# A cap on scatters in flight and smaller, later expert-weight loads in an attention and mixture-of-experts kernel

### What does this kernel compute?

```python
x = L0_attn_x
mod = (_silu(L0_c) @ L0_wmod).reshape(L0_c.shape[0], 6, 1, -1)
sa, ca, ga, sb, cb, gb = (mod[:, 0], mod[:, 1], mod[:, 2], mod[:, 3], mod[:, 4], mod[:, 5])
...
h = _layernorm(x, axis=-1) * (1 + ca) + sa
x = x + ga * _L0_attn_ref(h, ...)      # rope, causal softmax, 16 heads of 16
h = _layernorm(x, axis=-1) * (1 + cb) + sb
x = x + gb * _L0_ffn_ref(h, ...)

# inside _L0_ffn_ref: T = 1024 tokens, E = 64, C = 128, K = 8
logits = x @ router_weight.T
topw, topi = jax.lax.top_k(jax.nn.softmax(logits, axis=-1), K)
topw = topw / jnp.sum(topw, axis=-1, keepdims=True)
flat_e = topi.reshape(-1)
pos = ...                              # rank of each pick within its expert
xe = jnp.zeros((E, C, H), x.dtype).at[flat_e, pos].set(x_rep, mode='drop')
gu = jnp.einsum('ech,ehf->ecf', xe, gate_up_proj)
g, u = jnp.split(gu, 2, axis=-1)
ye = jnp.einsum('eci,eih->ech', _silu(g) * u, down_proj)
y = ...                                # gathered back, weighted by topw, summed over K
```

### What does the change do?

The scatters count on two semaphores in turn instead of one. In the first three batches each scatter, from the third on, is issued only after the scatter two before it has landed; the last batch is issued freely as before. The waits for all scatters wait for both semaphores. The first 32 experts' weights are loaded in eight pieces of four experts instead of four of eight, and the pieces wait for points in the attention: the end of attention of batch 1, its residual and its router product, the same three points of batch 2, and the first two of batch 3. The loads of the other 32 experts are unchanged.

```diff
--- before.py
+++ after.py
@@ -248,7 +248,7 @@
         v_slot = sem("slots_ready")
         g_sent = sem("rows_moved")
         g_free = sem("rows_free")
-        g_scat = sem("rows_scattered")
+        g_scat = [sem(f"rows_scattered{n}") for n in range(2)]
         g_rcol = sem("router_columns")
         xe_ld = [sem(f"slot_rows_loaded{j}") for j in range(NXE)]
         v_meta = sem("meta_copied")
@@ -360,13 +360,21 @@
             for a in range(NACC):
                 sp.dma_start(sums[a].rearrange("(n p) h -> p n h", p=P),
                              zero_row[:, None, 0:H].broadcast_to([P, ACCROWS // P, H])).then_inc(s_fill, 16)
-            for e0 in range(0, EARLY, GRP):
-                load_experts(e0, GRP, s_ew)
+            for n in range(EARLY // 4):
+                round_, step = 1 + n // 3, n % 3
+                if step == 0:
+                    sp.wait_ge(p_pv, 4 * round_ + 4)
+                elif step == 1:
+                    sp.wait_ge(v_x2, round_ + 1)
+                else:
+                    sp.wait_ge(p_log, round_ + 1)
+                load_experts(4 * n, 4, s_ew)
 
             sp.wait_ge(v_slot, B * TPB)
             load_experts(EARLY, GRP, s_lw[0])
 
-            sp.wait_ge(g_scat, 16 * K * B * TPB)
+            for n in range(2):
+                sp.wait_ge(g_scat[n], 8 * K * B * TPB)
 
             def load_slots(i, j, first):
                 e = GRP * i + j
@@ -460,14 +468,18 @@
                 for t in range(TPB):
                     pool.wait_ge(v_slot, TPB * b + t + 1)
                     for k in range(K):
+                        issued = K * (TPB * b + t) + k
+                        if 1 < issued < K * TPB * (B - 1):
+                            pool.wait_ge(g_scat[k % 2], 16 * (issued // 2))
                         pool.indirect_dma_start(
                             slot_rows, bass.IndirectOffsetOnAxis(ap=idx[:, t, k:k + 1], axis=0),
-                            src[:, t, :], None, bounds_check=SLOTS - 1, oob_is_err=False).then_inc(g_scat, 16)
+                            src[:, t, :], None, bounds_check=SLOTS - 1, oob_is_err=False).then_inc(g_scat[k % 2], 16)
 
 
             for b in range(B):
                 scatter(b)
-                pool.wait_ge(g_scat, 16 * K * (b + 1) * TPB)
+                for n in range(2):
+                    pool.wait_ge(g_scat[n], 8 * K * (b + 1) * TPB)
             router_columns(EARLY, E)
 
             def add_expert(e):
@@ -903,10 +915,11 @@
 
 
             pe.wait_ge(v_slot, TPB * B)
-            pe.wait_ge(g_scat, 16 * K * B * TPB)
+            for n in range(2):
+                pe.wait_ge(g_scat[n], 8 * K * B * TPB)
             keep_warm(7)
             pe.wait_ge(g_rcol, HC)
-            pe.wait_ge(s_ew, 16 * 3 * EARLY // GRP)
+            pe.wait_ge(s_ew, 16 * 3 * EARLY // 4)
 
             def expert_steps(i, j, first, last_):
                 s = GRP * i + j
```

### What does the profiler show before the change?

How to read it: one execution, slowest core, us unless ns; L and a number is a source line. 1 busy time by engine, 2 the same in 40 slices (tenths; PEclk the granted TensorE clock), 3 DMA queues, 4 the chain that set the end, 5 groups by cost and what they waited for, 6 DMA issues and landing times.

```text
span 400.8 us, 6790 instructions
## 1 busy us (share of the span) xinstructions
PE 282.2 (70%) x1825; PEld 188.9 (47%) x1825; DVE 208.3 (52%) x602; ACT 142.6 (36%) x408; POOL 176.9 (44%) x167
## 2 busy tenths in 40 slices
PE   8798999992699815989238610998789889997100
PEld 3344575561455504556114210777677677775000
DVE  3487887980279611772003620346565665565167
ACT  3144483180421623314121110455555456554000
POOL 5500000077300772005730176087888888888600
PEclk9899999998699955969655555899999999999555
DMA  5930999999990121001210057999999999876793
GB/s 170 350 103 2 289 333 348 383 254 325 314 225 8 67 100 49 2 0 46 101 66 0 11 171 219 246 286 224 233 214 236 210 207 156 141 109 76 153 333 108
DMA packets 67550, 68.78 MB, mean 172 GB/s; under 512 B 5489, under 2 KB 64166, under 8 KB 67528
## 3 DMA queue, kind: packets, MB, share of 16 engines
q1 hardware_dynamic: 55240, 52.09, 44.5%
q0 software_dynamic: 12288, 16.42, 21.8%
HBM read 37.77 MB, written 31.21 MB: 172 GB/s over the span
## 4 chain that ended last, share of the span: by engine, by line
PE 36%; DMA 17%; issue 13%; DVE 11%; another core or an unknown queue 9%; ACT 6%; POOL 5%; SPq 1%; DVEq 0%; POOLq 0%; ACTq 0%
DMA sum<-stage 15%; PE bank L659 6%; PE bank L700 6%; POOL slot_rows L463 3%; PE bank L806 3%; PE bank L776 2%; PE bank L733 2%; POOL sum L478 2%; DVE stage L1250 2%; PE bank L774 2%; ACT arena L525 2%; PE bank L760 2%; DMA arena<-sum 2%; DVE arena L1266 2%
## 5 line engine op out<-in xcount | busy, mean ns | idle before, releaser
L478 POOL DMA_INDIRECT sum<-stage x64 | 98.7, 1543 | 29.4 <-issue 14.1
L1250 DVE TENSOR_SCALAR stage<-bank,stage 128x256 f32<-128x256 f32 x64 | 34.7, 543 | 41.2 <-DMA sum<-stage 39.5
L463 POOL DMA_INDIRECT slot_rows<-stage x48 | 48.6, 1013 | 15.5 <-issue 15.5
L455 POOL COPY stage<-slot_idx 128x16 uint32<-128x16 uint32 x3 | 0.6, 196 | 119.6 <-DMA sum<-zero_row 62.8
L927 PE MATMUL bank<-arena,stage 128*128 (+1 forms) x256 | 53.2, 330 | 0.0
L659 PE MATMUL bank<-onesb 128*128 128x512 bf16 x105 | 33.3, 463 | 17.7 <-DMA slot_rows<-rows,slot_idx 16.6
L941 PE MATMUL bank<-arena,stage 96*128 (+1 forms) x128 | 42.3, 412 | 0.8 <-DVE stage L1250 0.8
L927 PEld LDWEIGHTS bank<-arena,stage 128*128 128x128 f32 x256 | 40.4, 191 | 1.1 <-ACT stage L625 0.4
L625 ACT ACTIVATE stage<-bank 128x256 f32<-128x256 f32 x64 | 24.5, 383 | 41.7 <-PE bank L918 28.7
L525 ACT ACTIVATE arena<-bank 128x512 f32<-128x512 f32 x48 | 27.0, 598 | 26.0 <-remote 17.5
L760 PE MATMUL bank<-arena 128*32 128x256 f32 (+1 forms) x256 | 16.9, 380 | 25.1 <-issue 21.6
(11 more groups left out here) (142 smaller groups left out, 503.7 us busy)
## 6 DMA issues: line engine op xcount, KB each, us to landing
slot_rows<-zero_row SPq DMA_DIRECT2D x8, 1040.0 KB, 13.8
stage<-slot_rows SPq DMA_DIRECT2D x64, 130.0 KB
arena<-in_gate_up SPq DMA_DIRECT2D x10, 768.0 KB
sum<-zero_row SPq DMA_DIRECT2D x4, 1152.0 KB, 12.2
arena<-in_gate_up SPq DMA_DIRECT2D x24, 192.0 KB
arena<-sum SPq DMA_DIRECT2D x16, 256.0 KB, 5.4
arena<-in_down SPq DMA_DIRECT2D x5, 768.0 KB
arena<-in_down SPq DMA_DIRECT2D x12, 192.0 KB
```

The source lines that it names most:

```text
L463: pool.indirect_dma_start(slot_rows, bass.IndirectOffsetOnAxis(ap=idx[:, t, k:k + 1], axis=0), src[:, t, :], None, bounds_check=SLOTS - 1, ...
L478: pool.indirect_dma_start(sums[a], bass.IndirectOffsetOnAxis(ap=meta[:, j, 2:3].bitcast(U32), axis=0), ye[:, j % NACC, :], None, bounds_ch ...
L1250: V.tensor_scalar(ye[:, q % NACC, :], bank[6 + q % 2][:, 0:H], gatew[:, q:q + 1], meta[:, q, 1:2], ALU.mult, ALU.mult).then_inc(v_ye, 1)
```

### How fast was the old version?

| what | value |
|---|---|
| median of 3 runs | 403.71 us (399.14 to 405.45) |
| the profiled execution's own time | 402.67 us |
| its span | 400.8 us |
| mean granted TensorE clock | 0.839 |
| PE busy | 282.2 us (70%) |
| DVE / ACT / POOL busy | 208.3 / 142.6 / 176.9 us |
| first three batches of scatters, first issue to last issue | 82.80 to 103.28, 132.70 to 152.48, 184.88 to 204.05 us |
| four groups of weight loads, issued | 72.25 to 115.55 us |
| share of the chain with no known releaser ("another core or an unknown queue") | 9% |

### What happened to the run time?

Run time went down by 6.5%.

The changed kernel takes 376.4 us (375.23 to 378.12), against 403.38 us for the kernel before; the ratio is 0.9355, 95% interval 0.931 to 0.940. The span of its profiled execution is 374.3 us, the mean granted clock 0.872.

The account below looks back on a forecast made before the run. The prediction took the serial chain of the attention rounds, not transfer volume, as the bound. From 403.7 us it subtracted 26 us of stalls and 1 us for loads and clock: 377 us, 8 times in 10 between 354 and 414 us.

Parts of the forecast that it names:

- The stalls cost about 50 us: In the attention rounds beside scatters: an excess of 17.2 us in each of three rounds, some 50 us in all.
- TensorE's clock: A small term of the forecast: up to 2 us gained from the weight loads and the clock together.
- The loads are not the cause: Weight loads beside the attention: the second batch stalls as long without them; spreading them should bring 0 to 3 us.
- Only half of the stall goes: Attention rounds under the cap: one scatter stays open nearly all the time, so about half of 50 us returns, 26 us.
- The longer batches stay hidden: Capped scatter batches take 27 us instead of 20.4 us, hidden since the next comes 50 us later, or about 35 us.
- Two allowed scatters go at a pace of 1.7 us: Scatter issue on GpSimd under the cap: (0.97 + 0.30 + 2.11) / 2, about 1.7 us per scatter.
- The sum: Whole kernel: 403.7 us less 26 us of stalls and 1 us for loads and clock gives 377 us.
- The other side: Attention rounds stall while any scatter is open, each 6.6 us longer; kernel about 423 us; slower by over 2%: 0.17.
- supply of instructions: ScalarE, VectorE and TensorE stop in the attention rounds because their instruction supply queues behind scatters; excess 17.2 us a round.

### Why the time came out as predicted, and which steps were wrong

**The main cause.** In the kernel before, the attention rounds stood still for some 17 us each while GpSimd issued 16 scatters (a batch) back to back, one every 1.28 us. The cap makes GpSimd pause, and the stalls vanish: a round takes 35 us instead of 50 to 52 us, and the last slot numbers are written at 180.9 instead of 234.8 us. With the cap alone the kernel takes 375.96 us, as with both parts (376.4 us); with the spread loads alone it takes 401.39 us, as before. About half of the 53.8 us is given back, since the capped scatters, delayed by the weight loads besides, become the chain that sets the start of the expert stage: from the last slot numbers to that start it is 42.3 us instead of 15.3 us.

**"The stalls cost about 50 us": right.** The prediction took ScalarE's stretch from a round's first exponential to its copy of the transposed keys, 28.0 us beside the second batch, less the 10.8 us of a round without scatters, times three. The routing is complete 53.8 us sooner. Part of it may be a term that the prediction had at 2 us or less with the loads, TensorE's clock: its mean granted clock rose from 0.90, 0.77 and 0.60 to 1.00, 0.95 and 0.86 in the three intervals between the slot numbers, and how much of that lay on the chain is not shown.

**"The loads are not the cause" of the stalls: right.** It was argued from the second batch, which stalled as long with no load running. The spread loads alone gave a ratio of 0.9988 (0.9943 to 1.0033).

**"Only half of the stall goes": wrong.** The prediction argued that one scatter at least stays open nearly all the time. The stalls go almost whole: the stretch is 12.6 and 11.7 us, where half of the excess would have left 19 us, and the rounds are as short. With the cap alone the first two scatters stayed open while GpSimd waited 7.7 us beside the large weight loads, and ScalarE's stretch was 11.2 us there. Pauses of about 1 us after each pair, and longer ones behind a load, are enough.

**"The longer batches stay hidden": wrong.** The prediction put a capped batch at 27 us, below a round of 35 us. It measured 34.7, 36.6 and 35.1 us. The missing term was what a weight load does to a landing: waits of up to 4.46 us where those away from a load are about 1.0 us. With copies and hand-over between them, the batches then left no room, and the last one, another 20 us, started 21 us after its slot numbers were ready.

**"Two allowed scatters go at a pace of 1.7 us": right in size, not in its working.** With the weights loaded before any scatter, a batch took 24.7, 25.2 and 24.6 us, 1.65 us from one scatter to the next. But the prediction read 2.1 us from issue to landing and 1.28 us between issues as two or three scatters open at once. The 2.11 us count from the start of the issue, so one or two are open, and by these rows the first has landed before the third is due, 2.56 us later: a cap of two would hold nothing back. It does, because GpSimd went on only about 3.25 us after it had begun the issue of the scatter it waited for; what fills the time beyond 2.11 us no run shows. That the sum of three terms came near is luck.

**The sum.** The forecast of 377 us against 376.4 us measured is therefore luck, two errors that cancel: some 28 us too little gained in the attention rounds (53.8 us instead of 26 us), and 27 us lost that the sum did not have. A reader who trusted the sum would have looked for the rest in the attention; it was in the scatters. That the loads were what stood in the way is shown by loading them first: 368.72 us, although the first scatter then starts 20 us later.

**The other side.** The feared case, a stall that lasts as long as any scatter is open, did not come. Nor is it a matter of how many are open. With no cap at all and scatters 2.84 us apart (GpSimd wrote to a scratch tile in between) up to three were open beside the weight loads, and ScalarE's stretch was 11.1 and 11.7 us. With a cap of three, a round beside scatters that started every 1.28 us, of which only one or two were open, still took 50.6 us in the one execution that was profiled. Spaced 1.65 us apart, by the cap of two with the weights loaded first, two rounds took 34.3 and 36.5 us. So what the stall depends on is how densely GpSimd issues, and what the kernel takes is set by two chains, attention and scatters: with the scatters 2.84 us apart a batch took 43 us and the kernel 399.32 us, no faster than before.

**What stays open.** By what route dense scatters hold up the other engines is not settled. That their supply of instructions is held up was the prediction's reading, and one thing in the trace speaks for it. TensorE under the first batch, in the kernel before:

```profile
102.50 1.50 PE L712 MATMUL bank<-stage,arena 128*128 128x128 f16 x11
105.73 0.22 PE L712 MATMUL bank<-stage,arena 128*128 128x128 f16 x1 [1.73 <-issue]
106.44 0.39 PE L712 MATMUL bank<-stage,arena 128*128 128x128 f16 x4 [0.50 <-issue]
```

These 16 transposes stand one behind the other in the program, with no wait between them, and still TensorE stops for 1.73 and 0.50 us in their midst. But the queues that the profile labels as instruction queues show next to nothing there: one packet of 8 KB from 82 to 107 us, and two, of 16 and 8 KB and about 1 us or less, from 132 to 155 us. If instructions are late, these packets do not show it. Against a plain lack of DMA time speaks that the scatters' queue took only 25.7% of the DMA engines from 132 to 155 us and nothing else of note ran there, and that a run with a quarter of the bytes in each scatter stalled as long. The Trainium skill ("Runtime: NRT & Kernel Launch", Instruction fetch mechanics) says that each sequencer fetches its program in blocks of 16 KiB by a DMA queue of its own, mostly hidden; the page of the profile agrees on the size for one queue, 0.18 MB in 11 packets of queue 8, while queue 14 has 0.09 MB in 11 packets, and no run here shows what a block waits for. The Trainium skill ("DMA: Bandwidth & Descriptors", SWDGE vs HWDGE vs iDMA) says that a DMA engine takes its internal queues in turn and changes between them only at packet boundaries. By that rule shorter packets would have let other queues in sooner; with a quarter of the bytes the packets shrank from 2.8 to 1.0 KB on average, and the kernel took 405.76 us in its one run, so the remedy is not borne out.

### What carries over to other kernels?

When several engines stop together beside a row of indirect DMAs, for releasers that the profile cannot name, space out the issues before anything else. Judge the result by whole rounds and not by the stretch that stalled: with the cap of three that stretch took 13.0 us while its round took 50.6 us, for the stall had moved to where the scatters then lay. Then follow the spaced DMAs themselves: they are now longer, and what they wait for (here bulk loads that delay each landing) belongs on the path. A total that agrees with the forecast says nothing on its terms; the times at which each batch's results are written do.

### What was unexpected of the hardware?

Scatters of 128 rows every 1.28 us stalled TensorE, VectorE and ScalarE by some 17 us a batch, although the scatters kept the DMA engines only 25.7% busy, and as much at 6.6% with short rows; scatters 2.84 us apart, uncapped, did not stall them, although up to three were open at once. A bulk load of 1.2 MB beside capped scatters lengthened one wait for a landing from about 1.0 us to 4.46 us.
